# Weights bounded in pairs from the first block on, own scales for the first halves of the second sample, and more unread products ahead of the first waits

## The chip, the cores and the metric

The kernel runs on the 8 cores of one Trainium2 chip. Each core has four samples of 32 of its own, and there is no communication between cores. The time is the device time of the slowest core in microseconds (us). The profile is of one execution on its slowest core, core 2. The engines are TensorE (PE; its weight loads are PEld), VectorE (DVE), ScalarE (ACT), GpSimd (POOL) and SyncE (SP), which issues most of the transfers.

## The reference

```python
# x (32, 128, 2048): 32 samples, 128 channels, length 2048
h = conv1d(x, weight, groups=4, kernel 9, padding 4)   # out (n, c, l)
h = h + (cond_128 @ c_weight.T)[:, :, None] + bias[None, :, None]
y = h @ W_base.T + b_base                              # W_base 2048 x 2048
z = h @ A[active].T                                    # 4 experts of rank 8
alpha = softmax(log(prior[active] + 1e-12) + h @ router_W.T + router_b)
out = x + y + sum_e alpha_e * (z_e @ B_e.T) * 2.0
```

Everything is float32. The length 2048 is the contracted dimension of the large product.

## The kernel before

TensorE multiplies 16-bit floats. Each float32 operand is therefore scaled by a power of two and split into a high half (written by ScalarE) and a low half (VectorE: scaled value minus the high half). A product is three matmuls: high x high, high x low, low x high. The power of two comes from a bound on the operand, found on the chip, and that takes a fixed chain over four engines:

1. ScalarE sums the absolute values of a tile (sum_x, sum_w; sum_abs, L528).
2. VectorE spreads the sums (spread: a transpose at L791 and a reduce at L792) and counts up the semaphore ready.
3. TensorE multiplies by ones (bound, L1288 to L1290), so that each partition has the result, and counts up bounded.
4. VectorE reads it (take, L781), makes the scale (scale, L785) and for weights its inverse (L781 again). scale_x and scale_w do this.
5. ScalarE makes the high half (high_x L552, high_w L573), VectorE the low half (low_x L830, low_w L866), and TensorE may start.

The work of one core: 16 conv tiles n, four for each sample t. Tiles 0 and 1 are multiplied in float32 without a split (conv_whole, L1331). The others take three parts of 8 matmuls (conv_part, L1307: "high", "taps" with the low half of the taps T, "rest" with the low half of x). Tiles come in steps: STEPS = (0), (1), (2,3), (4,5), (6,7), (8,9) ... (14,15), so step 2 is the second half of sample 0 and steps 3 and 4 are sample 1. The result lies in four banks of C. VectorE adds the context term and rescales (stage, L838; needs the scale of the sample, scale_h), ScalarE writes the high half h (high_h, L556), VectorE the low half (low_h, L844).

The large product goes by blocks W0 to W15 of 128 output rows, each in two halves of 1024. The units are (W0 to W4 with samples 0 and 1), (W0 to W4 with samples 2 and 3), (W5 to W7 with all four): units 0 to 12. A unit has three parts of 16 matmuls for two samples: high h with each half of the weights (L1393 with the high and L1397 with the low half), and low h (L1412). Its first part waits for the weights' low half and for the elimination of the unit two back, which uses the same bank (leave, L966 and L972 on VectorE). Blocks 8 to 15 go in pairs with a scheme of seven products for a pair of blocks (product, L1493 to L1495). Their weights share a bound for two blocks.

The order of all queues is written out by hand: one list of calls for each of ScalarE, VectorE and TensorE, and each engine works through its own in that order. A call that waits holds up all calls behind it. scale_h(t) is a chain of small ops on VectorE: hb, hi, hsc, hu, then the scaled context (L821) and the factor of the conv result (L824, L826). Before each of the first bounds TensorE does some products that nobody reads (warm, L1316): 8, 9 and 2 of them.

The weights lie in four slots of raw. The load of block b waits for the low halves of block b-4.

Of the kernel before, what the change touches and what calls it, by code (L numbers as in the profile page):

```python
# [7 lines left out]
ALU = mybir.AluOpType  # L8
# [8 lines left out]
P = 128  # L17
# [57 lines left out]
BC, BX, BS, BW, BA, BZ, BQ = 0, 1, 3, 7, 23, 26, 30  # L75
NBOUND = 34

def adaln_ffn(nc, xc, xr, tconv, ctx_w, cw, wt, ar, loraB, b_base, active, out):
    with ExitStack() as ctx:
# [131 lines left out]
        x_scale = sem("x_scale")  # L211
        x_hi = [sem(f"x_hi{s}") for s in range(NSTEP)]
# [124 lines left out]
        def xcol(s):  # L337
            return s if s < 3 else 2 + STEPS[s][0] // 4
# [118 lines left out]
        def _(pool):  # L457
# [15 lines left out]

            def number_rows():
# [29 lines left out]
            spread_cond()  # L504
            number_rows()
# [13 lines left out]
        def _(act):  # L519
# [143 lines left out]
            sum_w(0)
            high_x(5)
# [106 lines left out]
        def _(dve):  # L771
# [866 lines left out]
```

## Time and profile before

| | |
|---|---|
| median of 3 runs | 216.16 us (215.87 to 216.64) |
| profiled execution | 216.21 us |
| its span on core 2, first to last instruction | 214.4 us |
| spans of the 8 cores | 213.4 to 214.4 us |
| TensorE busy | 203.8 us (95%), 1937 matmuls |
| TensorE weight loads | 168.0 us (78%) |
| VectorE busy | 182.4 us (85%), 386 instructions |
| ScalarE busy | 152.0 us (71%), 219 instructions |
| GpSimd busy | 26.3 us (12%) |
| transfers | 35.5 MB, mean 166 GB/s |
| granted clock of TensorE | 1.0 in all 40 slices |

The 1.8 us between the span and the time of the execution lie around the program. Times in the trace are us from the span's start. Matmuls overlap: their start-to-start distance is shorter than the length that is shown for one.

### The profile page before, as it was taken

The numbers are of one execution on the slowest core, as the hardware profiler recorded it, in microseconds if no ns is written. First come the engines' busy times: TensorE is split into PE (matmuls) and PEld (weight loads), VectorE is DVE, ScalarE is ACT, GpSimd is POOL, SyncE is SP. The second block draws the span as 40 slices with busy tenths as digits, with TensorE's granted clock in tenths as the row PEclk, the third lists the DMA queues.
The fourth block names the chain that finished last, engine by engine and source line by source line (L and its number), as shares of the span: only waits on it lengthen the run. The fifth ranks groups of instructions, "written<-read, shape, count | busy, mean of one in ns | idle before, by whom it ended". The sixth has DMA issues, their size and how long they took to land.

```text
span 214.4 us, 4909 instructions; the slowest of 8 cores (213.4 to 214.4 us)
## 1 busy us (share of the span) xinstructions
PE 203.8 (95%) x1937; PEld 168.0 (78%) x1937; DVE 182.4 (85%) x386; ACT 152.0 (71%) x219; POOL 26.3 (12%) x39
## 2 busy tenths in 40 slices
PE   1997899989999999999999999999999999999994
PEld 1886899879899889998544444788888888888894
DVE  6569999999999979998699988899989989991084
ACT  2568989999999996471167699899569958921400
POOL 4000006860000000000004004101000300110200
PEclk9999999999999999999999999999999999999999
DMA  5999996549966300734455988995894550091083
GB/s 107 281 330 331 335 307 232 121 172 270 269 218 200 142 3 0 248 50 197 132 165 107 294 197 106 244 262 141 117 290 162 54 131 13 0 144 56 0 101 98
DMA packets 11781, 35.53 MB, mean 166 GB/s; under 512 B 1616, under 2 KB 2384, under 8 KB 9616
## 3 DMA queue, kind: packets, MB, share of 16 engines
q1 hardware_dynamic: 9216, 30.34, 46.2%
q0 software_dynamic: 2256, 4.76, 14.7%
q8 instruction: 15, 0.25, 0.5%
q10 hardware_dynamic: 288, 0.13, 0.2%
q14 instruction: 6, 0.05, 0.1%
HBM read 27.36 MB, written 7.86 MB: 164 GB/s over the span
## 4 chain that ended last, share of the span: by engine, by line
PE 81%; DVE 11%; issue 6%; POOL 1%; ACT 1%; POOLq 0%; DVEq 0%
PE Y L1412 12%; PE Y L1393 12%; PE Y L1397 12%; PE Y L1495 6%; PE Y L1493 6%; PE Y L1494 6%; PE C L1307 4%; PE C L1493 3%; PE C L1495 3%; PE C L1494 3%; PE C L1331 2%; DVE W L866 2%; DVE xh L830 2%; DVE xf L838 2%; PE C L1423 2%
## 5 line engine op out<-in xcount | busy, mean ns | idle before, releaser
L1393 PE MATMUL Y<-h,W 128*128 128x256 f16 (+1 forms) x208 | 55.3, 297 | 0.9 <-DVE W L866 0.9
L1397 PE MATMUL Y<-h,W 128*128 128x256 f16 (+1 forms) x208 | 55.3, 296 | 0.0
L528 ACT ACTIVATE junk<-raw 128x2048 bf16<-128x2048 f32 x16 | 30.5, 1909 | 0.7 <-DMA raw<-wt 0.5
L1307 PE MATMUL C<-T,xh 128*128 128x256 f16 (+1 forms) x336 | 29.0, 246 | 1.5 <-ACT xh L552 0.9
L1412 PE MATMUL Y<-h,W 128*128 128x256 f16 (+1 forms) x208 | 29.9, 297 | 0.0
L502 POOL DMA_DIRECT2D out<-T x14 | 12.1, 864 | 144.7 <-ACT T L604 132.9
L1307 PEld LDWEIGHTS C<-T,xh 128*128 128x128 f16 x336 | 26.2, 98 | 3.9 <-issue 1.2
L1393 PEld LDWEIGHTS Y<-h,W 128*128 128x128 f16 x208 | 20.2, 97 | 7.9 <-DVE W L866 1.1
L1412 PEld LDWEIGHTS Y<-h,W 128*128 128x128 f16 x208 | 20.0, 98 | 7.4
L1397 PEld LDWEIGHTS Y<-h,W 128*128 128x128 f16 x208 | 20.3, 97 | 6.7
L1493 PE MATMUL Y<-xf,W 128*128 128x256 f16 x88 | 24.0, 273 | 0.0
L1494 PE MATMUL Y<-xf,W 128*128 128x256 f16 x88 | 24.0, 272 | 0.0
L1495 PE MATMUL Y<-xf,W 128*128 128x256 f16 x88 | 24.0, 272 | 0.0
L872 DVE SCALAR_TENSOR_TENSOR W<-raw,ws,W 128x1024 f16<-128x1024 f32 x16 | 20.4, 1279 | 0.7 <-ACT W L581 0.7
L866 DVE SCALAR_TENSOR_TENSOR W<-raw,ws,W 128x1024 f16<-128x1024 f32 x16 | 20.4, 1278 | 0.3 <-ACT W L573 0.2
L581 ACT ACTIVATE W<-raw,ws 128x1024 f16<-128x1024 f32 x16 | 17.7, 1152 | 3.2 <-DVE ws L785 3.1
L573 ACT ACTIVATE W<-raw,ws 128x1024 f16<-128x1024 f32 x16 | 18.2, 1138 | 0.5 <-DVE ws L785 0.5
L604 ACT ACTIVATE T<-C,linv 128x128 f32<-128x128 f32 x56 | 15.2, 387 | 1.6 <-PE C L1423 1.1
L596 ACT COPY cx<-Y 128x256 f32<-128x256 f32 x11 | 4.1, 369 | 14.7 <-PE Y L1495 14.3
L528 ACT ACTIVATE junk<-xf 128x1032 bf16<-128x1032 f32 (+1 forms) x8 | 8.0, 1001 | 5.6 <-DMA xf<-xc 5.4
L612 ACT ACTIVATE xres<-xres,biasT 128x512 f32<-128x512 f32 x16 | 11.0, 732 | 0.0
L972 DVE SCALAR_TENSOR_TENSOR xres<-Y,yinv,xres 128x128 f32<-128x128 f32 x32 | 9.5, 346 | 1.7 <-PE Y L1412 1.3
(213 smaller groups left out, 470.9 us busy)
## 6 DMA issues: line engine op xcount, KB each, us to landing
raw<-wt SPq DMA_DIRECT2D x16, 1024.0 KB, 8.0
xres<-xr SPq DMA_DIRECT2D x16, 256.0 KB, 6.2
out<-xres SPq DMA_DIRECT2D x15, 256.0 KB, 3.2
xf<-xc SPq DMA_DIRECT2D x7, 516.0 KB, 11.4
out<-T POOLq DMA_DIRECT2D x14, 256.0 KB, 5.5
T<-tconv SPq DMA_DIRECT2D x2, 384.0 KB, 7.4
xf<-xc SPq DMA_DIRECT2D x2, 258.0 KB, 6.7
cw_sb<-cw SPq DMA_DIRECT2D x1, 144.0 KB, 2.7
```

The costliest lines, as they stand in the source:

```text
L528: nc.scalar.activation(junk[:, 0:n], x, ACT.Abs, scale=times, accum_out=col).then_inc(x_sum, 1)
L573: nc.scalar.activation(w16(2 * b + half, 0), raw_half(b, half), ACT.Copy, scale=ws[:, b:b + 1]).then_inc(w_hi, 1)
L581: nc.scalar.activation(w16(half_no(j, k), 0), pair_half(j, k), ACT.Copy, scale=ws[:, b:b + 1]).then_inc(w_hi, 1)
L866: nc.vector.scalar_tensor_tensor(out=w16(no, 1), in0=raw_half(b, half), scalar=ws[:, b:b + 1], in1=w16(no, 0), op0=ALU.mult, op1=ALU.subtr ...
L872: nc.vector.scalar_tensor_tensor(out=w16(no, 1), in0=pair_half(j, k), scalar=ws[:, b:b + 1], in1=w16(no, 0), op0=ALU.mult, op1=ALU.subtrac ...
L1307: mm = nc.tensor.matmul(o[:, lo:hi_, :], x[:, gi, j:j + 2 * P - 1:2], T16[:, wp, g, s * P:s * P + (hi_ - lo) * CG], start=first and gi == ...
L1393: nc.tensor.matmul(o, w0, hh, start=kb == 0, stop=False)
L1397: nc.tensor.matmul(o, w1, hh, start=False, stop=False)
L1412: my = nc.tensor.matmul(o, w16(2 * b + kb // HKB, 0)[:, kb % HKB * P:(kb % HKB + 1) * P], hl, start=False, stop=kb == KB - 1)
L1493: nc.tensor.matmul(o, w0, high, start=first and r == 0, stop=False, skip_group_check=not first)
L1494: nc.tensor.matmul(o, w1, high, start=False, stop=False, skip_group_check=not first)
L1495: mp = nc.tensor.matmul(o, w0, low, start=False, stop=r == R - 1, skip_group_check=not first)
```

## The change

Four things change.

Weight blocks 0 to 7 get one bound for two blocks, as blocks 8 to 15 have it already: spread_w(0), scale_w(0) and bound("w0") serve W0 and W1, and so on. w1, w3, w5 and w7 drop out of all lists. A pair's bound needs the sums of both blocks.

The places of the remaining bounds in TensorE's order change. w0 stood inside conv(8) and w1 inside conv(9); now w0 stands between conv(10) and conv(9). w2 was inside unit 1 and w3 inside conv(15); now w2 is inside conv(15). w4 was inside unit 2 (and w5 inside unit 4); now w4 stands between conv(14) and unit 3. w6 and w7 were around unit 5's second part; now w6 is behind it.

Steps 3 and 4, the two halves of sample 1, get bounds and scales of their own (x3, x4) where there was one bound (s1) for both. Each can be split as soon as its own sum is there. scale_h(0) and scale_h(1) are divided: the chain up to hsc and hu stays on VectorE (know_h), and the ops that scale the context and the factor are GpSimd's. stage of samples 0 and 1 waits for a new semaphore, h_scale.

The unread products: 22 before bound("c"), 9 behind it (8 before), 11 behind bound("q") (9) and 4 behind bound("x1") (2).

The lists of ScalarE, VectorE and TensorE are put in a new order around this. The diff, cut, with its indentation shortened:

```diff
@@ -344,18 +348,18 @@
...
-READY = ["c", "q", "x1", "x0", "x2", "s1", "s2", "w0", "w1", "s3", "w2", "w3", "w4", "w5", "ab", "w6", "w7", "w8", "z"]
-SUMMED = ["c", "q", "x1", "x2", "x0", "s1", "s2", "w0", "w1", "s3", "w2", "w3", "w4", "ab", "w5", "w6", "w7", "w8", "z"]
-TAKEN = ["c", "q", "x1", "x2", "x0", "s1", "s2", "w0", "w1", "s3", "w2", "w3", "w4", "ab", "w5", "w6", "w7", "w8", "z"]
-SUMS = ["x1", "ctx", "x2", "s1a", "s1b", "s2a", "s2b", "w0", "w1", "s3b", "w2", "s3a", "w3", "w4", "w5", "b", "w6", "w7",
+READY = ["c", "q", "x1", "x2", "x0", "x3", "x4", "s2", "w0", "s3", "w2", "w4", "ab", "w6", "w8", "z"]
+SUMMED = ["c", "q", "x1", "x2", "x0", "x3", "x4", "s2", "w0", "s3", "w2", "w4", "ab", "w6", "w8", "z"]
+TAKEN = ["c", "q", "x1", "x2", "x0", "x3", "x4", "s2", "w0", "s3", "w2", "w4", "ab", "w6", "w8", "z"]
+SUMS = ["x1", "ctx", "x2", "x3", "x4", "s2a", "s2b", "w0", "w1", "s3b", "w2", "s3a", "w3", "w4", "w5", "b", "w6", "w7",
         "w8", "w9"]
...
-BEFORE_Z = 17
-
-PAIRED = range(NB, NOB, 2)
+BEFORE_Z = 14
+
+PAIRED = range(0, NOB, 2)
 PAIRS = [f"w{b}" for b in PAIRED]
-READY, SUMMED, TAKEN = READY + PAIRS[1:], SUMMED + PAIRS[1:], TAKEN + PAIRS[1:]
+READY, SUMMED, TAKEN = READY + PAIRS[NB // 2 + 1:], SUMMED + PAIRS[NB // 2 + 1:], TAKEN + PAIRS[NB // 2 + 1:]
 R_AT = {k: i + 1 for i, k in enumerate(READY)}
...
@@ -471,6 +476,17 @@
...
+    def scale_h(t):
+
+        pool.wait_ge(h_known, t + 1)
+        nc.gpsimd.tensor_scalar(ctxs[:, t, :], ctxb[:, t, :], hsc[:, t:t + 1], None, ALU.mult)
+        cols = H_COLS[t]
+        if t == 0:
+
+            nc.gpsimd.tensor_copy(usc[:, 0:2], hsc[:, 0:1].to_broadcast([P, 2]))
+            cols = slice(2, 3)
+        nc.gpsimd.tensor_scalar(usc[:, cols], xu[:, cols], cu[:, 1:2], hsc[:, t:t + 1], ALU.mult, ALU.mult).then_inc(h_scale, 1)
+
...
@@ -531,7 +549,7 @@
...
         t, q = divmod(a, 4)
-        key, item, col = (f"x{a}", BX + s, 0) if t == 0 else (f"s{t}" + "ab"[q // 2], BS + t, q // 2)
+        key, item, col = (f"x{s}", BX + s, 0) if t < 2 else (f"s{t}" + "ab"[q // 2], BX + 3 + t, q // 2)
         sum_abs(key, slots(xf, XF, s).rearrange("p a b -> p (a b)"), (b - a) * 2 * XW, bt[:, item, col:col + 1])
...
@@ -568,12 +586,12 @@
...
     def high_w(b, half):
-        act.wait_ge(w_scale, b + 1)
+        act.wait_ge(w_scale, b // 2 + 1)
         slot_free(2 * b + half)
-        nc.scalar.activation(w16(2 * b + half, 0), raw_half(b, half), ACT.Copy, scale=ws[:, b:b + 1]).then_inc(w_hi, 1)
+        nc.scalar.activation(w16(2 * b + half, 0), raw_half(b, half), ACT.Copy, scale=ws[:, b // 2 * 2:b // 2 * 2 + 1]).then_inc(w_hi, 1)
     def high_p(j, k):
-        act.wait_ge(w_scale, NB + j + 1)
+        act.wait_ge(w_scale, NB // 2 + j + 1)
         if k in (S1, S2, S4, S3):
@@ -649,19 +667,19 @@
...
     sum_x(2)
+    high_x(2)
     high_t(1)
-    high_x(2)
     sum_x(3)
     sum_x(4)
+    high_x(3)
+    high_x(4)
     sum_x(5)
-    high_x(3)
     sum_x(6)
-    high_x(4)
     high_h(1)
+    sum_w(0)
+    high_x(5)
     high_h(0)
     high_h(2)
-    sum_w(0)
-    high_x(5)
     high_h(3)
@@ -805,25 +823,25 @@
...
-    def scale_h(t):
-        cols = slice(0, 3) if t == 0 else slice(2 + t, 3 + t)
-        dve.wait_ge(x_scale, X_AT[f"s{t}"] if t else max(X_AT[k] for k in ("x0", "x1", "x2")))
+    def know_h(t):
+        cols = H_COLS[t]
+        dve.wait_ge(x_scale, X_AT[f"s{t}"] if t > 1 else max(X_AT[k] for k in (("x0", "x1", "x2"), ("x3", "x4"))[t]))
         link(invert(xu[:, cols], xs[:, cols]))
         bound = xu[:, cols]
-        if t == 0:
+        if t < 2:
             link(nc.vector.tensor_reduce(ht[:, :], xu[:, cols], AX.X, ALU.add))
...
         link(scale(hsc[:, t:t + 1], hi[:, t:t + 1]))
-        invert(hu[:, t:t + 1], hsc[:, t:t + 1])
+        invert(hu[:, t:t + 1], hsc[:, t:t + 1]).then_inc(h_known, 1)
+
+    def scale_h(t):
+
+        know_h(t)
         nc.vector.tensor_scalar(ctxs[:, t, :], ctxb[:, t, :], hsc[:, t:t + 1], None, ALU.mult)
-        if t == 0:
-
-            nc.vector.tensor_copy(usc[:, 0:2], hsc[:, 0:1].to_broadcast([P, 2]))
-            cols = slice(2, 3)
-        link(nc.vector.tensor_scalar(usc[:, cols], xu[:, cols], cu[:, 1:2], hsc[:, t:t + 1], ALU.mult, ALU.mult))
+        link(nc.vector.tensor_scalar(usc[:, H_COLS[t]], xu[:, H_COLS[t]], cu[:, 1:2], hsc[:, t:t + 1], ALU.mult, ALU.mult))
@@ -833,6 +851,8 @@
...
         t, gp = a // 4, a % 4 // 2
+        if t < 2:
+            dve.wait_ge(h_scale, t + 1)
         for n in range(a // 2 * 2, b):
@@ -849,21 +869,21 @@
...
     def spread_w(b):
-        dve.wait_ge(x_sum, 1 + A_AT[f"w{b + 1 if b in PAIRED else b}"])
+        dve.wait_ge(x_sum, 1 + A_AT[f"w{b + 1}"])
         spread(f"w{b}")
...
         scale(ws[:, c], wi[:, c]).then_inc(w_scale, 1)
-        dve.wait_ge(w_scale, b + 1 if b < NB else NB + (b - NB) // 2 + 1)
+        dve.wait_ge(w_scale, b // 2 + 1)
         link(invert(wu[:, c], ws[:, c]))
...
     def low_w(b, half):
-        dve.wait_ge(w_scale, b + 1)
+        dve.wait_ge(w_scale, b // 2 + 1)
         dve.wait_ge(w_hi, 2 * b + half + 1)
         no = 2 * b + half
-        nc.vector.scalar_tensor_tensor(out=w16(no, 1), in0=raw_half(b, half), scalar=ws[:, b:b + 1], in1=w16(no, 0),
+        nc.vector.scalar_tensor_tensor(out=w16(no, 1), in0=raw_half(b, half), scalar=ws[:, b // 2 * 2:b // 2 * 2 + 1], in1=w16(no, 0),
                                        op0=ALU.mult, op1=ALU.subtract).then_inc(w_lo, 1)
...
@@ -1126,58 +1146,55 @@
...
     scale_x("x1")
     low_t(0)
+    spread_x("x2")
     bound_x0()
-    spread_x("x2")
     scale_x("x2")
     scale_x("x0")
+    know_h(0)
+    low_x(2)
+    spread_x("x3")
     low_t(1)
-    low_x(2)
-    scale_h(0)
-    spread_x("s1")
+    scale_x("x3")
+    spread_x("x4")
     stage(1)
-    scale_x("s1")
+    scale_x("x4")
+    low_x(3)
     stage(0)
-    scale_h(1)
-    low_x(3)
+    know_h(1)
     stage(2)
     low_x(4)
     spread_x("s2")
     low_h(1)
-    low_h(0)
     scale_x("s2")
     stage(3)
     low_x(5)
-    spread_w(0)
     stage(4)
     low_x(6)
+    low_h(0)
+    spread_w(0)
     low_h(2)
     scale_w(0)
-    spread_w(1)
+    low_w(0, 0)
+    low_w(0, 1)
     low_h(3)
-    low_w(0, 0)
     low_h(4)
-    low_w(0, 1)
-    scale_w(1)
     scale_h(2)
     low_w(1, 0)
     spread_x("s3")
+    low_w(1, 1)
+    stage(6)
+    scale_x("s3")
     spread_w(2)
-    stage(6)
-    low_w(1, 1)
-    scale_x("s3")
-    spread_w(3)
     stage(5)
+    low_x(8)
     scale_w(2)
-    low_x(8)
     low_x(7)
     low_w(2, 0)
     leave(0)
-    spread_w(4)
     low_w(2, 1)
-    scale_w(3)
     leave(1)
     bound_a()
-    spread_w(5)
+    spread_w(4)
     low_w(3, 0)
     scale_w(4)
@@ -1191,18 +1208,15 @@
...
     leave(3)
     stage(7)
+    low_h(8)
     spread_w(6)
-    low_h(8)
-    spread_w(7)
     low_h(7)
     scale_ab()
-    scale_w(5)
     leave(4)
     bias_logits()
-    scale_w(6)
     low_a()
     low_w(5, 0)
-    scale_w(7)
+    scale_w(6)
     leave(5)
     low_b()
@@ -1500,66 +1514,68 @@
...
             nc.tensor.transpose(Q[:, t * P:(t + 1) * P], zcat[:, t, :], ident[:, :]).then_inc(z_turned, 1)
+    pe.wait_ge(ones_made, 1)
+    warm(22)
     bound("c")
-    warm(8)
+    warm(9)
     context()
     bound("q")
-    warm(9)
+    warm(11)
     bound("x1")
-    warm(2)
+    warm(4)
     conv_whole(1)
-    conv_whole(0, between=("x2", "x0"))
-    conv(2)
+    bound("x2")
+    conv_whole(0, between=("x0",))
+    conv_part(2, "high")
     conv_part(3, "high")
-    bound("s1")
+    conv_part(2, "rest")
+    bound("x3")
+    conv_part(3, "rest")
+    conv_part(2, "taps")
+    bound("x4")
     conv_part(3, "taps")
-    conv_part(3, "rest")
     conv(5)
     conv(4)
     conv_part(7, "high")
+    conv_part(7, "taps")
     bound("s2")
-    conv_part(7, "taps")
     conv_part(7, "rest")
     conv(6, taps_last=True)
     conv_part(8, "high")
-    bound("w0")
     conv_part(8, "taps")
     conv_part(8, "rest")
     conv(11)
     conv(10)
+    bound("w0")
     conv_part(9, "high")
-    bound("w1")
     conv_part(9, "taps")
     conv_part(9, "rest")
     unit(0)
+    unit_part(1, 0)
     bound("s3")
-    unit_part(1, 0)
-    bound("w2")
     unit_part(1, 1)
     unit_part(1, 2)
     conv_part(15, "high")
-    bound("w3")
+    bound("w2")
     conv_part(15, "rest")
     conv_part(15, "taps")
...
     unit_part(2, 0)
     unit_part(2, 1)
-    bound("w4")
     unit_part(2, 2)
     conv(14)
+    bound("w4")
     unit(3)
     conv_part(13, "high")
...
     conv_part(13, "taps")
     unit_part(4, 0)
-    bound("w5")
     unit_part(4, 1)
     unit_part(4, 2)
     unit_part(5, 0)
+    unit_part(5, 1)
     bound("w6")
-    unit_part(5, 1)
-    bound("w7")
     unit_part(5, 2)
     unit(6)
...
```

## Rows read from the trace of the kernel before

**Rows 1.** Waits of all engines: who waited for whom, total us, times, longest.

```profile
PE Y L1393 <- DVE W L866: 0.9, 1, 0.9
ACT junk L528 <- DMA raw<-wt: 0.5, 1, 0.5
```

**Rows 2.** TensorE in order of time, 0 to 50 us: start, length, line, tiles.

```profile
4.00 1.01 PE L1316 MATMUL Y<-ones 128*128 128x128 bf16 x8
5.74 2.08 PE L1296 MATMUL Y<-ctx_in,cx 128*128 128x128 f32 x8 [0.72 <-POOL cx L472]
...
9.15 4.51 PE L1331 MATMUL C<-T,xf 128*128 128x256 f32 x24
...
30.22 6.10 PE L1307 MATMUL C<-T,xh 128*128 128x256 f16 x72
36.16 0.17 PE L1290 MATMUL E_<-bm,ones 128*128 128x1 bf16 x1
...
37.50 0.27 PE L1393 MATMUL Y<-h,W 128*128 128x256 f16 x1
...
41.00 1.91 PE L1412 MATMUL Y<-h,W 128*128 128x256 f16 x16
...
45.59 0.28 PE L1393 MATMUL Y<-h,W 128*128 128x256 f16 x1 [0.91 <-DVE W L866]
```

**Rows 3.** TensorE in order of time, 50 to 75 us.

```profile
53.09 0.27 PE L1393 MATMUL Y<-h,W 128*128 128x256 f16 x1
...
56.58 0.17 PE L1290 MATMUL E_<-bm,ones 128*128 128x1 bf16 x1
...
62.08 0.27 PE L1393 MATMUL Y<-h,W 128*128 128x256 f16 x1
...
72.84 0.27 PE L1393 MATMUL Y<-h,W 128*128 128x256 f16 x1
```

**Rows 4.** VectorE in order of time, 33 to 70 us.

```profile
33.34 0.15 DVE L781 TENSOR_SCALAR wi<-Z 128x1 int32<-128x1 int32 x1
...
33.90 0.21 DVE L791 STREAM_TRANSPOSE btT<-bt 128x32 f32<-128x32 f32 x1
...
34.25 1.23 DVE L844 TENSOR_TENSOR h<-xf,h 128x1024 f16<-128x1024 f32 x1
35.39 1.28 DVE L866 SCALAR_TENSOR_TENSOR W<-raw,ws,W 128x1024 f16<-128x1024 f32 x1
...
39.48 0.15 DVE L781 TENSOR_SCALAR xu<-xs 128x1 int32<-128x1 int32 x1
...
40.98 1.28 DVE L866 SCALAR_TENSOR_TENSOR W<-raw,ws,W 128x1024 f16<-128x1024 f32 x1
...
51.69 0.61 DVE L972 SCALAR_TENSOR_TENSOR xres<-Y,yinv,xres 128x128 f32<-128x128 f32 x2
...
68.84 1.28 DVE L838 SCALAR_TENSOR_TENSOR xf<-C,usc,cx 128x1024 f32<-128x1024 f32 x1
```

**Rows 5.** ScalarE in order of time, 7 to 71 us.

```profile
7.76 0.19 ACT L528 ACTIVATION_READ_ACCUMULATOR junk<-xf 128x1 f32 x1
...
10.28 1.06 ACT L528 ACTIVATE junk<-xf 128x1032 bf16<-128x1032 f32 x1 [0.46 <-DMA xf<-xc]
...
29.78 1.16 ACT L552 ACTIVATE xh<-xf,xs 128x1032 f16<-128x1032 f32 x1 [0.46 <-PE C L1307]
...
36.85 1.90 ACT L528 ACTIVATE junk<-raw 128x2048 bf16<-128x2048 f32 x1
...
69.24 1.28 ACT L633 ACT_TABLE_LOAD   x1
...
70.65 1.03 ACT L556 CAST h<-xf 128x1024 f16<-128x1024 f32 x1
```

**Rows 6.** GpSimd in order of time, 34 to 46 us.

```profile
34.56 1.05 POOL L482 TENSOR_SCALAR arf<-actf,pcol 128x4 f32<-128x4 f32 x1
...
43.15 2.60 POOL L493 TENSOR_SCALAR brf<-actf,pmask,brf 128x1 f32<-128x1 f32 x4
```

More of the change, by code:

```diff
@@ L73 @@
 STEP_OF = {n: i for i, (a, b) in enumerate(STEPS) for n in range(a, b)}
-BC, BX, BS, BW, BA, BZ, BQ = 0, 1, 3, 7, 23, 26, 30
-NBOUND = 34
+BC, BX, BW, BA, BZ, BQ = 0, 1, 8, 24, 27, 31
+NBOUND = 35
 def adaln_ffn(nc, xc, xr, tconv, ctx_w, cw, wt, ar, loraB, b_base, active, out):
@@ L211, in adaln_ffn @@
         x_scale = sem("x_scale")
+        h_known = sem("h_known")
+        h_scale = sem("h_scale")
         x_hi = [sem(f"x_hi{s}") for s in range(NSTEP)]
@@ L337, in xcol @@
         def xcol(s):
-            return s if s < 3 else 2 + STEPS[s][0] // 4
+            return s if s < 5 else 3 + STEPS[s][0] // 4
+        H_COLS = (slice(0, 3), slice(3, 5), slice(5, 6), slice(6, 7))
         def rows(b):
@@ L366, in adaln_ffn @@
         B_PREV = {k: ([j for j in SUMMED[:i] if B_BANK[j] == B_BANK[k]] or [None])[-1] for i, k in enumerate(SUMMED)}
-        COLUMNS = {"c": (BC, 1), "x0": (BX, 1), "x1": (BX + 1, 1), "x2": (BX + 2, 1), "q": (BQ, 4), "ab": (BA, 3), "z": (BZ, NT)}
-        COLUMNS.update({f"s{t}": (BS + t, 1) for t in range(1, NT)})
-        COLUMNS.update({f"w{b}": (BW + b, 2 if b in PAIRED else 1) for b in range(NOB)})
+        COLUMNS = {"c": (BC, 1), "q": (BQ, 4), "ab": (BA, 3), "z": (BZ, NT)}
+        COLUMNS.update({f"x{s}": (BX + s, 1) for s in range(5)})
+        COLUMNS.update({f"s{t}": (BX + 3 + t, 1) for t in range(2, NT)})
+        COLUMNS.update({f"w{b}": (BW + b, 2) for b in PAIRED})
         ADDED = (NOB - 2, NOB - 1)
@@ L504, in _ @@
             spread_cond()
+            for t in range(2):
+                scale_h(t)
             number_rows()
@@ L547, in high_x @@
                 a, b = STEPS[s]
-                act.wait_ge(x_scale, X_AT[f"x{a}" if a < 4 else f"s{a // 4}"])
+                act.wait_ge(x_scale, X_AT[f"x{s}" if a < 8 else f"s{a // 4}"])
                 for n in range(a, b):
@@ L965, in leave @@
                 b, ts = UNITS[u]
-                nc.vector.tensor_scalar(yinv[:, b, ts[0]:ts[1]], hu[:, ts[0]:ts[1]], wu[:, b:b + 1], 0.25, ALU.mult, ALU.mult).then_inc(y_undo, 1)
+                nc.vector.tensor_scalar(yinv[:, b, ts[0]:ts[1]], hu[:, ts[0]:ts[1]], wu[:, b // 2 * 2:b // 2 * 2 + 1], 0.25, ALU.mult, ALU.mult).then_inc(y_undo, 1)
                 dve.wait_ge(y_undo, u + 1)
@@ L1585, in _ @@
                     if k == A11 and j < NPAIR - 1:
-                        bound(PAIRS[j + 1])
+                        bound(PAIRS[NB // 2 + j + 1])
                     if j and k in (A11, S1):
```

## The prediction, on record before the change was run

> **What bounds the kernel now.** I read the waits first, then TensorE's queue in order of time, then VectorE's and ScalarE's queues beside it. The longest waits of the span belong to engines that are ahead. TensorE is busy for 203.8 of 214.4 us, and after 45.59 us its queue has no gap. Its last wait is 0.9 us for a low half of weights [rows 1]. A change in the first 75 us therefore reaches the end one for one, if the later waits keep their slack. They have it for weights: unit 5, at 72.84, uses W0 again, whose low half was made from 35.39 on [rows 3, 4]. The three queues are tight only in the early part. Transfers are not the limit there: ScalarE waits for a weight transfer once, for 0.5 us [rows 1].
>
> So the question is when TensorE comes to a few marks: unit 0 at 37.50, the second half of unit 1 at 45.59, unit 2 at 53.09, the second half of unit 3 at 62.08 and unit 5 at 72.84 [rows 2, 3]. I walk all three queues in their new order, with the prices below.
>
> **Prices (start to start, back to back).** VectorE: a weight half or an x step to its low part 1.20 (1.28 busy, 0.08 of it overlaps the next); low_h 1.14; stage 1.20 (half-size 0.65); a spread 0.35; scale_w 0.56 (three small ops, 33.34 to 33.90); scale_h 1.50 (39.48 to 40.98), of which know_h is 1.14; a two-sample leave 0.8 (0.61 and a small op ahead of it) [rows 4]. ScalarE: high_w and high_x 1.05 (1.16 busy), sum of one x step 1.05 to 1.23 (1.06 and the 0.19 of its read-out), sum of a weight block 1.90, high_h 0.95 [rows 5]. TensorE: a part of a conv (8 matmuls) 0.66, from 72 matmuls between 30.22 and 36.16; a part of a unit (16 matmuls) 1.75, the 1.91 of the row less the tail of its last matmul [rows 2]. Handing over costs 0.04 to 0.05; from the bound's matmul to VectorE's reading of it is 0.27.
>
> **Removed.** Four weight bounds less on VectorE: 4 x (0.35 + 0.56) = 3.6 us. Six small ops of scale_h move to GpSimd: 0.7 us. Added: one more x bound, 0.6, and one reduce, 0.2. VectorE has 3.5 us less to do. That pays only where VectorE is what TensorE waits for with work in hand.
>
> **Up to the bound of W0.** The extra warming matmuls take 22 x 0.107 = 2.35 us (a spacing of 128 columns at 1.2 GHz, as in the first row of rows 2: eight in 1.01 with the last one's tail) from 1.04 us, before the first bound at 3.95, so they delay nothing. They may raise the clock earlier, which would halve the 2.1 us of the context products. What that can give is bounded: x1's sum comes at 7.95 [rows 5], so the first conv starts at 8.75 instead of 9.15 [rows 2]. It then ends at 11.45, but x2's sum, which starts at 10.28 [rows 5], makes the bound of x2 ready only at 11.92. TensorE waits, and conv_whole(0) ends at 14.9 against 15.1 before. I count nothing for it (bounds: 0.25 lost if the clock stays low, since four 0.107 matmuls stand where two stood; 0.2 gained).
>
> From there VectorE sets the pace. It waits for x0's bound behind the first half of conv_whole(0), at 13.42 + 0.27, and has finished know_h(0) at 15.24. Then, packed: low_x(2) 1.20, spread 0.35, low_t 0.94, scale 0.27, spread 0.35, stage(1) 0.65, scale 0.27, low_x(3) 1.20, stage(0) 0.65, know_h(1) 1.14, stage(2) 1.20, low_x(4) 1.20, spread s2 0.35, low_h(1) 0.60, scale 0.27. That is 10.64, so s2's scale is known at 26.0. ScalarE then does high_x(5) 1.05, high_h(0) 0.51, high_h(2) and high_h(3) 0.95 each, and begins high_x(6) at 29.5. Before it began at 29.78 [rows 5], because then only one high_h stood between. TensorE is through conv(8) at 29.8 and waits for it to 30.7; conv(11) and conv(10) end at 34.6. The same point before is one part ahead of the bound at 36.16, at 35.50 [rows 2]. The lead is 0.9 us. Its bounds: 0, if the queues lose as much again; 2.8, if TensorE never waits from 14.95 on (9 convs x 1.97 = 17.7, so 32.7).
>
> **Units 0 and 1.** The bound of W0 now stands at that point, call it B, and both halves of W0 hang on it. Its cover is conv(9), 3 x 0.66 + 0.03 = 2.0 us. The answer takes: VectorE reads at B + 0.27, scale out 0.61, high_w 0.65 to 1.80, low_w 1.84 to 3.12. Unit 0 starts at B + 3.17: 1.17 lost. Next, ScalarE does sum_x(8) and high_w(0,1) until 3.89, low_w ends at 5.21, TensorE wants it at 4.92: 0.34 lost. VectorE does low_h(3) and low_h(4) only then, until 7.49; unit 0's third part wants them at 7.01: 0.53 lost. scale_h(2) 1.50 and low_w(1,0) 1.28 end at 10.19; wanted at 9.28: 0.96 lost. Together 3.0. Before, this stretch lost 1.04, the 0.9 of [rows 1] with the tail of a matmul. Net +1.9, less the lead of 0.9: the second half of unit 1 starts at B + 12.02 = 46.6 against 45.59, +1.05.
>
> **Unit 2.** VectorE's queue runs dry at 50.5 and waits for the bound of W2, which TensorE reaches at 50.83, behind conv(15)'s first part. From 51.10: scale_w 0.56, low_x(7) 1.20, low_w(2,0) 1.20, leave(0) 0.8, so y is free for unit 2 at 54.9. TensorE is there at 54.3. Unit 2 starts at 54.98 against 53.09 [rows 3]: +1.9.
>
> **Units 3 to 5.** high_w(2,1) stands behind sum_w(4): another 0.2 at unit 2's second half. TensorE ends conv(14) at 62.42, and only there comes the bound of W4, which before was done inside unit 2, at 56.58 [rows 3]. On VectorE, scale_w(4) stands ahead of low_w(3,1), so everything behind it waits: read at 62.69, scale 0.56, low_w(3,1) to 64.53. Unit 3's second half wants it at 64.2: 0.4 lost, start 64.6 against 62.08: +2.5. Queued behind it are leave(2) 0.8, low_w(4,0) 1.20, scale_h(3) 1.44, spread 0.48, low_w(4,1) 1.20, two low_h 2.27: stage(8) runs from 71.8 to 73.1, where before stage(7), which follows it, began at 68.84 [rows 4]. ScalarE then has high_h(8) 1.06, the table load 1.28 and the log 0.12 ahead of high_h(7), which ends at 76.6; before it began at 70.65 [rows 5]. Unit 5 wants it at 75.3 and starts at 76.7: 1.4 lost, against 72.84 +3.9.
>
> Behind unit 5 I find slack for all of VectorE's lag, so nothing is added or given back. Against the profiled execution's own 216.21 (0.05 over the median shown): 216.2 + 3.9 = **220.1 us**.
>
> **GpSimd's part.** The trace has small GpSimd ops of 0.33 to 0.34 us, but 1.05 us for one at 34.56, which ends 0.13 after VectorE's low_h of 34.25 does; in a row of four, three short ones pass beside a stage, and the last takes 1.29 beside a low_w (2.60 in total) [rows 4, 6]. So its ops wait for VectorE's ops on two SBUF tiles. scale_h(0)'s three ops start at 15.3, behind low_x(2) to 16.5 and perhaps low_t to 17.8: done by 18.0, and stage(1) wants them at 18.3. Covered. If all three are held, 3 x 1.29 = 3.9, stage(1) is 0.9 late, and so is everything behind it.
>
> The Trainium skill's page SBUF — State Buffer, section Who interferes with whom, says that a VectorE instruction with two SBUF inputs contends with a GpSimd instruction that reads SBUF, and that whoever comes second is fully blocked. The rows agree with it [rows 6]. By that rule, moving these ops to GpSimd costs up to a VectorE instruction each.
>
> **Rivals.**
> (a) Faster: the 3.5 us taken from VectorE are what counts. TensorE runs from 14.95 without waiting, B = 32.7, and the answers to the paired bounds lie behind other work: 216.2 - 2.8 - 1.0 = 212.4. It decides if the answer to W0's bound takes less than conv(9)'s 2.0 us. For it: VectorE is busy nearly throughout. Against: the 3.17 is made of four durations of this trace. Even at B = 32.7 the chain behind it leaves +2.0.
> (b) No change: lead 2 us instead of 0.9, later marks with their old slack: 216.2 to 216.8.
> (c) Slower, but less: the low_w and y waits come as above, while VectorE's order around W4's bound costs nothing at unit 5, or the lead is 2.8: 217.5 to 218.7.
> (d) GpSimd late, by the rows of group 6: 220.1 + 0.9 = 221.0. The page's rule gives this one too.
>
> **Chances.** Forecast (218.8 to 220.8) 0.6, (c) 0.18, (d) 0.1, (b) 0.05, (a) 0.07. The range leaves out (a), (b) and the far ends of the rest: 217.5 to 221.5. About 0.3% is what a measurement of this kernel tells from no change. Faster 0.07, same 0.05, slower 0.88.
>
> **What would show it.** Unit 0 about 3.2 us behind the bound of W0, with TensorE idle ahead of it; VectorE idle for over 1 us ahead of the small op that reads W4's bound, and a gap on TensorE in unit 3; unit 5 waiting for ScalarE's high_h. Wrong: unit 0 right behind conv(9), no idle time of VectorE at the two bounds, or x3 and x4 scales late.

## The result and the profile after

The kernel after takes 220.99 us (median of 6 runs, 220.50 us and more), the one before in the same session 216.40 us. One run of each took 253 us, in that of after with the four cores of one die at a granted clock of 0.82; the medians here and in experiments 2, 4 and 6 count one such run, the ratios leave them out. The ratio is 1.0189, 95% interval 1.0152 to 1.0226: **slower by 1.9%**. The two medians, 2.1% apart, lie within it. Forecast: 220.1 us, 217.5 to 221.5, slower with a chance of 0.88. The profiled execution of after took 221.08 us, with a span of 219.3 us on its slowest core, core 1.

The head of the profile's page after the change (busy us, share, instructions). TensorE is busy for 2.9 us more than core 2 was before. The 27 additional unread products make 2.0 us of it (4.49 against 2.51 us); the rest was not separated. VectorE has 20 instructions less and is busy for 2.5 us less.

```profile
span 219.3 us, 4942 instructions; the slowest of 8 cores (217.3 to 219.3 us)
PE 206.7 (94%) x1965; PEld 168.5 (77%) x1965; DVE 179.9 (82%) x366; ACT 151.9 (69%) x219; POOL 30.5 (14%) x44
```

The waits after the change, all engines, as in [rows 1]: engine, line, tile, who released it; total us, times, longest. Before, TensorE waited once from unit 0 to unit 5, for 0.9 us. Now VectorE waits 2.2 us for W4's bound (L1302), and TensorE waits for weights, ahead of unit 5 (the "issue" row, to which the profile gives no cause), for y and for low h.

```profile
DVE W L886 <- ACT W L591: 2.8, 4, 1.1
DVE wi L799 <- PE Z L1302: 2.2, 1, 2.2
PE Y L1407 <- DVE W L886: 2.0, 3, 1.1
DVE wi L799 <- PE E_ L1302: 1.7, 3, 0.8
PE Y L1407 <- issue: 1.4, 1, 1.4
PE C L1321 <- ACT xh L570: 0.8, 1, 0.8
PE Y L1407 <- DVE xres L992: 0.5, 1, 0.5
PE Y L1426 <- DVE h L864: 0.4, 1, 0.4
```

TensorE in order of time, core 1, the answer to [rows 2, 3] (start, length, tiles, idle before). In brackets stand the gaps. The first conv starts at 8.16 on this core. Core 2 of before had 9.15, but the medians over the cores are 8.35 and 8.43, so most of that difference lies between the cores. TensorE then waits 0.94 us at x2's bound. From 34.80, W0's bound, to unit 0 at 38.10 it is 3.3 us.

```profile
1.04 2.53 PE L1330 MATMUL Y<-ones 128*128 128x128 bf16 x22 [1.04 <-DVE ones L1127]
...
4.99 1.16 PE L1310 MATMUL Y<-ctx_in,cx 128*128 128x128 f32 x8 [0.27 <-POOL cx L477]
...
8.16 2.89 PE L1345 MATMUL C<-T,xf 128*128 128x256 f32 x16
11.99 0.18 PE L1304 MATMUL Z<-bm,ones 128*128 128x1 bf16 x1 [0.94 <-DVE bm L810]
...
30.81 4.12 PE L1321 MATMUL C<-T,xh 128*128 128x256 f16 x48 [0.78 <-ACT xh L570]
...
34.80 0.16 PE L1302 MATMUL E_<-bm,ones 128*128 128x1 bf16 x1
34.82 2.14 PE L1321 MATMUL C<-T,xh 128*128 128x256 f16 x24
38.10 0.27 PE L1407 MATMUL Y<-h,W 128*128 128x256 f16 x1 [1.15 <-DVE W L886]
...
45.00 0.28 PE L1407 MATMUL Y<-h,W 128*128 128x256 f16 x1 [0.66 <-DVE W L886]
...
55.06 0.28 PE L1407 MATMUL Y<-h,W 128*128 128x256 f16 x1 [0.49 <-DVE xres L992]
...
62.59 0.16 PE L1302 MATMUL Z<-bm,ones 128*128 128x1 bf16 x1
...
64.72 0.28 PE L1407 MATMUL Y<-h,W 128*128 128x256 f16 x1 [0.19 <-DVE W L886]
...
77.02 0.27 PE L1407 MATMUL Y<-h,W 128*128 128x256 f16 x1 [1.39 <-issue]
```

VectorE and ScalarE around the two bounds (same core). The read of W0's bound comes 0.21 us behind the bound. ScalarE makes the first high half from 35.39 to 36.54, and only then can VectorE make the low half: it has no other work in these 1.13 us. In the second block, high_h(8) at 73.33, the table load, the log and high_h(7) at 75.79 follow each other without a gap; high_h(7) ends at 76.8 and unit 5 starts at 77.02.

```profile
35.01 0.16 DVE L799 TENSOR_SCALAR wi<-E_ 128x1 int32<-128x1 int32 x1 [0.78 <-PE E_ L1302]
...
36.67 1.29 DVE L886 SCALAR_TENSOR_TENSOR W<-raw,ws,W 128x1024 f16<-128x1024 f32 x1 [1.13 <-ACT W L591]
...
62.80 0.16 DVE L799 TENSOR_SCALAR wi<-Z 128x1 int32<-128x1 int32 x1 [2.24 <-PE Z L1302]
```

```profile
73.33 1.03 ACT L574 CAST h<-xf 128x1024 f16<-128x1024 f32 x1
74.38 1.28 ACT L651 ACT_TABLE_LOAD   x1
75.67 0.21 ACT L651 ACTIVATE pri<-pri 128x4 f32<-128x4 f32 x1
75.79 1.03 ACT L574 CAST h<-xf 128x1024 f16<-128x1024 f32 x1
```

Since cores differ by some tenths, the steps are compared by the median over the 8 cores of each profiled execution. "1b" is the second half of unit 1, "3b" that of unit 3, and the last row is the start of the last matmul. All values are us from the span's start.

| mark | before | after | change | forecast |
|---|---|---|---|---|
| conv(10) ends | 34.83 | 34.47 | -0.36 | -0.9 |
| unit 0 | 36.84 | 37.81 | +0.97 | +0.3 |
| 1b | 44.86 | 46.47 | +1.61 | +1.05 |
| unit 2 | 52.34 | 54.74 | +2.40 | +1.9 |
| 3b | 61.34 | 64.39 | +3.05 | +2.5 |
| unit 5 | 72.10 | 76.65 | +4.55 | +3.9 |
| last matmul | 210.57 | 215.11 | +4.54 | +3.9 |

The median core's span grows by less, from 213.65 to 217.80 us (+4.15), which fits the ratio (1.9% of 216.40 is 4.1 us). Behind the last matmul some 0.4 us less pass than before; the cause of that is open.

### The profile page after: what moved, and what is told of

Read it like the earlier page. It is cut to its first block, busy times and chain, and to the rows that moved or that the text cites. A ratio compares the mean times of both kernels' runs of the same rounds, so it can differ in the third digit from the quotient of the medians.

```text
span 219.3 us, 4942 instructions; the slowest of 8 cores (217.3 to 219.3 us)
## 1 busy us (share of the span) xinstructions
PE 206.7 (94%) x1965; PEld 168.5 (77%) x1965; DVE 179.9 (82%) x366; ACT 151.9 (69%) x219; POOL 30.5 (14%) x44
## 4 chain that ended last, share of the span: by engine, by line
PE 50%; issue 14%; DVE 14%; DMA 13%; ACT 7%; POOL 1%; SPq 1%; DVEq 0%; POOLq 0%; ACTq 0%
PE Y L1426 6%; DMA out<-T 5%; PE C L1321 5%; PE Y L1407 5%; PE Y L1507 5%; PE Y L1411 5%; PE Y L1509 5%; PE Y L1508 5%; DMA out<-xres 4%; DMA xf<-xc 4%; DVE W L886 2%; PE C L1507 2%; PE C L1509 2%; PE C L1508 2%; ACT junk L546 2%
## 5 line engine op out<-in xcount | busy, mean ns | idle before, releaser
L1407 PE MATMUL Y<-h,W 128*128 128x256 f16 (+1 forms) x208 | 55.5, 297 | 4.0 <-DVE W L886 2.0
L518 POOL DMA_DIRECT2D out<-T x14 | 12.1, 863 | 148.8 <-ACT T L622 138.3
L1407 PEld LDWEIGHTS Y<-h,W 128*128 128x128 f16 x208 | 20.3, 97 | 12.5 <-issue 2.9
L570 ACT ACTIVATE xh<-xf,xs 128x1032 f16<-128x1032 f32 x7 | 8.0, 1154 | 4.4 <-DVE xs L803 4.1
## 6 DMA issues: line engine op xcount, KB each, us to landing
xf<-xc SPq DMA_DIRECT2D x7, 516.0 KB, 10.9
```

The lines of the kernel that those rows point to most:

```text
L1407: nc.tensor.matmul(o, w0, hh, start=kb == 0, stop=False)
```

## The experiments

Marks below are such medians over 8 cores, each of one execution. Unit 5 is the most telling: from there to the last matmul the median core took 138.5 us in all 14 profiled executions. A ratio is to the kernel before, on the same chip. The experiments ran on four chips (1 to 4, 5 to 8, 9 and 10, 11 and 12), but the marks of before are from the first session alone, and marks differ by some tenths where nothing was changed: conv(2) starts at 14.58 in after, at 14.90 in experiment 1 and at 14.23 in experiment 6. A difference of a single mark below some 0.4 us tells nothing by itself, and the length of a stretch says more than the mark at its end.

**1. W4's bound a conv earlier.** After, with:

```diff
-conv(14)
 bound("w4")
+conv(14)
 unit(3)
```

> The changed kernel with one line moved: the bound of W4 stands ahead of conv(14) instead of behind it. My theory: VectorE's wait of 2.2 us for this bound shrinks to about 0.3, all that is queued behind it (low_w(3,1) to stage(8)) comes about 2 us earlier, the gaps of TensorE at unit 3's second half (0.4) and at unit 5 (1.4) vanish, and unit 5 starts near 74.9 instead of 76.6: 1.5 to 1.8 us less than the changed kernel. Rival: the table load and sums in ScalarE's queue, or VectorE's work as such, hold unit 5, and the time stays within 0.5 us.

219.49 us, ratio 1.0101 (1.0061 to 1.0142). Unit 5 at 75.11 is 1.5 us earlier than in after, though unit 0, ahead of the edit, was 0.3 late in this execution. The stretch from unit 0 to unit 5 is 1.9 us shorter (36.97 against 38.84), and so much, 0.9%, lies between the ratios too. On its slowest core TensorE has no gap left between unit 2 and unit 5: the row "PE Y L1407 <- issue 1.4" is gone. So the gap at unit 5, which looks like one of ScalarE's order, was VectorE's 2.2 us at the bound, passed down the queues.

**2. The paired bounds alone**, in before (the bounds w0 to w7, their places and the orders around them as in after, the rest as it was; cut):

```diff
-PAIRED = range(NB, NOB, 2)
+PAIRED = range(0, NOB, 2)
...
 conv(10)
+bound("w0")
 conv_part(9, "high")
-bound("w1")
```

> The kernel before with only the paired weight bounds and their new places and orders; x bounds, scale_h and unread products as before. My theory: the whole loss is here, so unit 0 starts 3.2 us behind the bound of W0, and the time is 4 to 5 us over the kernel before, like the changed kernel or up to 0.7 slower. Rival: the x bounds, the GpSimd ops or the unread products cost part of it; then this one is clearly (over 1 us) faster than the changed kernel.

222.53 us, ratio 1.0222 (1.0169 to 1.0275). Unit 5 at 77.16: +5.06. From conv(10)'s end to unit 5 it takes 42.15 us, as in after (42.17); before took 37.27. The pairs, with the places and orders that came with them, are enough for the whole loss. This run does not separate the pairing from the places; experiments 1, 5 and 7 move places alone.

**3. All but the pairs**: after, with single bounds for W0 to W7, in the places of before (cut):

```diff
-PAIRED = range(0, NOB, 2)
+PAIRED = range(NB, NOB, 2)
...
 conv_part(8, "high")
+bound("w0")
```

> The changed kernel with the weight bounds single again, at the places and in the orders of the kernel before; own x3 and x4 scales, GpSimd's part of scale_h and the unread products stay. My theory: conv(10) ends at about 34.7, unit 0 starts right behind conv(9) at 36.8, and the time is 0 to 1 us below the kernel before. Rival: the early part loses too (GpSimd's ops or the wait for x2's bound), and the time is over 0.5 us above the kernel before.

216.67 us, ratio 0.9973 (0.9944 to 1.0003). The times, which are the slowest core's, are not behind before's. On the median core of the profiled execution, however, unit 5 stands at 73.16 us, 1.1 us behind before's. From conv(10)'s end to unit 5 it takes 38.32 us (after 42.17, before 37.27): unit 0 starts 0.35 later than right behind conv(9), where the expectation had it, and the weights of units 0 and 1 cost another 0.7. Without the pairs most of the loss is gone, and the gain that was expected did not come.

**4. The unread products alone**, in before:

```diff
+pe.wait_ge(ones_made, 1)
+warm(22)
 bound("c")
-warm(8)
+warm(9)
```

(And 11 and 4 behind the next two bounds, instead of 9 and 2.)

> The kernel before with only the unread products of the change (22, 9, 11, 4). My theory when I predicted: the gain of about 1 us in the context products ends in the wait for x2's sum, so within 0.3 us. Second possibility, seen in the trace of the changed kernel, where the first conv starts at 8.16 instead of 9.15: here the bounds of x2 and x0 stand behind the first half of conv_whole(0) and not ahead of it, so they come up to 0.9 us earlier than at 13.5, and 0.4 to 0.9 us reaches the end.

216.85 us, ratio 0.9974 (0.9948 to 1.0000). Unit 5 at 72.38 (before 72.10). Nothing is gained on the median core; the second possibility missed.

**5. W0's bound two parts of a conv earlier**, in after:

```diff
-conv(10)
+conv_part(10, "high")
 bound("w0")
+conv_part(10, "taps")
+conv_part(10, "rest")
```

(scale_w(0) also ahead of low_h(2) on VectorE.)

> The changed kernel with the bound of W0 behind conv(10)'s first part instead of behind conv(10), and on VectorE scale_w(0) ahead of low_h(2). Nothing else moves. My theory: the answer takes the same 3.2 us but now has 3.3 us of conv work over it, so unit 0 starts right behind conv(9) and everything behind it comes 1.2 to 1.7 us earlier; conv(10) to unit 5 shrinks from 42.2 us to 40.3 to 41. Rival: the low halves of h and ScalarE's sums set the pace of units 0 and 1, then under 0.5 us comes back.

219.07 us, ratio 1.0138 (1.0068 to 1.0208). Unit 0 at 36.43 (after 37.81), unit 5 at 75.25: 1.4 us given back, about what the bound was moved (two parts of 0.66). From conv(9)'s start to unit 0 it takes 2.0 us, conv(9)'s own length, where after took 3.3. So the cover that was added came back one for one, until the gap was closed. What the small op on VectorE adds was not tried by itself.

**6. high_x(6) ahead of high_h(3)** in ScalarE's queue, in after:

```diff
 high_h(2)
-high_h(3)
 high_x(6)
+high_h(3)
```

> The changed kernel with high_x(6) ahead of high_h(3) in ScalarE's list, so only two high_h stand between it and high_x(5). My theory: the lead that the own scales of the second sample bring was lost in this place. TensorE's wait of 0.8 us ahead of conv(11) vanishes, conv(10) ends about 0.8 earlier, and since all later marks hang on the bound behind it, the time falls by 0.7 to 0.9 us. Rival: W1's sum, which the pair's bound also needs and which ends at 32.5 either way, takes the place of the wait; then nothing is gained.

219.59 us, ratio 1.0146 (1.0067 to 1.0224). Conv(10) ends at 33.11 instead of 34.47, unit 5 at 75.38. This execution was already 0.4 ahead at conv(8), in front of the edit; from conv(8) to conv(11) it takes 1.98 us instead of 2.92. So the 0.78 us at 30.81 was the order of one cast, worth 0.9 us. Counted from conv(2) to the end of conv(10), before took 20.1 us, after 20.0 and this one 18.9: of the 1.2 us that the changes ahead of W0's bound give with this cast moved, 1.0 lay behind it.

**7. Experiments 1, 5 and 6 together**, and W2's bound ahead of conv(15) (W0's bound one part later than in 5):

```diff
+bound("w2")
 conv_part(15, "high")
-bound("w2")
```

> The changed kernel with the bounds of W0, W2 and W4 each some work earlier (W0 behind conv(10)'s second part, W2 ahead of conv(15), W4 ahead of conv(14)), scale_w(0) ahead of low_h(2) and high_x(6) ahead of high_h(3). My theory: the gains of these moves nearly add up (1.3 + 0.8 + 1.9 + 0.5), so the time comes within 0.5 us of the kernel before, from either side: the paired bounds cost by where they stand, not by being paired. Rival: with pairs both blocks' sums must be there first, and 1.5 us or more of loss stay.

216.65 us, ratio 1.0001 (0.9966 to 1.0036). Unit 5 at 72.37. With the pairs kept, moving calls within the queues takes the whole loss of time away. The stretch from conv(10)'s end to unit 5 is still 1.9 us longer than before's (39.2 against 37.3); conv(10) ends 1.7 us earlier and pays for it. What it still waits for, on its slowest core:

```profile
DVE wi L799 <- PE E_ L1302: 2.0, 4, 0.6
PE Y L1407 <- DVE W L886: 1.1, 2, 0.6
PE Y L1407 <- issue: 0.7, 1, 0.7
PE Y L1426 <- DVE h L864: 0.4, 1, 0.4
```

Whether the rest is a price of pairing as such, and whether the lead at conv(10) comes from VectorE's saved work, no run separates.

**8. GpSimd's part undone**: after, with the scaling ops of scale_h(0) and scale_h(1) back on VectorE:

```diff
-know_h(0)
+scale_h(0)
...
-know_h(1)
+scale_h(1)
```

> The changed kernel with the ops of scale_h(0) and scale_h(1) back on VectorE. My theory: VectorE is packed from 15 to 26 us, so these ops (0.4 and 0.36) come into its chain, s2's scale, high_x(6) and the bound of W0 come 0.8 us later, and the time rises by 0.6 to 0.9 us over the changed kernel. Rival: GpSimd's ops, of 2.7 us for the first sample because they wait for VectorE's two-input ops, hold stage(1), so taking them away costs nothing or gains up to 0.3.

222.08 us, ratio 1.0274 (1.0197 to 1.0350), against after's 1.0189. Conv(10) ends at 35.37 (after 34.47), unit 5 at 77.54 (76.65): by the marks the move to GpSimd is worth 0.9 us; between the ratios lie 0.85% or 1.8 us, with intervals that overlap.

**9. A hybrid** of what had paid (cut): single bounds for W0 and W1, pairs from W2 on, every bound ahead of other work, x2's and x0's bounds between the halves of conv_whole(0), high_x(6) first.

```diff
-PAIRED = range(0, NOB, 2)
+PAIRED = range(2, NOB, 2)
...
 conv_part(8, "taps")
+bound("w0")
...
 conv_part(9, "high")
+bound("w1")
```

> Meant to beat both. Single bounds for W0 and W1 (W0's inside conv(8), W1's inside conv(9)), pairs from W2 on, with W2's bound inside unit 1 and W4's inside unit 2; own x3 and x4 scales, GpSimd's part of scale_h and the unread products stay; high_x(6) ahead of high_h(3); the bounds of x2 and x0 between the halves of conv_whole(0) as before, so that TensorE does not wait 0.9 us for x2's bound. My theory: with three bound chains less, VectorE (2.7 us less work) is no longer what holds unit 2; conv(10) ends near 33, unit 0 starts right behind conv(9), unit 5 near 71 instead of 72.1, and the time is 0.7 to 1.5 us (0.3 to 0.7%) under the kernel before. Rival: TensorE then waits for leave(0) and the weights as before, and the time is within 0.3% of it.

Nine times: 214.97, 215.17, 215.50 and 215.82 us, and five of 219.34 to 220.63; the median is 219.34 against before's 217.63. The ratio of 0.9895 (0.9860 to 0.9931) is of the first group alone. The second group seems to be of the kernel's making, so that ratio alone would flatter it: before's runs beside it (216.15 to 218.44 us, and one of 252) have no such group, and in its profiled execution cores 3, 4 and 6 waited about 5 us on ScalarE for the gathered rows of loraB, the other five did not.

**10. Experiment 7, with the x bounds as in 9**:

```diff
-bound("x2")
-conv_whole(0, between=("x0",))
+conv_whole(0, between=("x2", "x0"))
```

> The kernel with all bounds ahead (e7) and, beside it, the bounds of x2 and x0 between the halves of conv_whole(0) and high_t(1) ahead of high_x(2), as in the kernel before. My theory: TensorE's wait of 0.9 us for x2's bound goes, know_h(0) and all behind it on VectorE come 0.7 us earlier, and the time falls 0.3 to 0.8 us below that of e7, to 0.2 to 0.4% under the kernel before. Rival: W1's sum and the later waits swallow it, and it stays at the time of e7.

217.20 us, ratio 0.9981 (0.9958 to 1.0005). Unit 5 at 72.56: no more than experiment 7.

**11 and 12. The hybrid's two groups**, on one chip. Number 11 is the hybrid with the sum over the gathered rows behind other sums, and the bound that uses it moved back with it; 12 is the hybrid again.

```diff
 high_w(4, 0)
-sum_b()
 high_w(4, 1)
 add_bias(3)
 sum_w(6)
 add_bias(4)
 sum_w(7)
+sum_b()
```

> The kernel of e9_hybrid with one step moved: ScalarE takes the sum over the gathered rows of loraB (2.1 us, with its read) behind the sums of W6 and W7, some 7 us later than in e9 where nothing is late; VectorE forms the columns for that bound behind stage(7), and TensorE takes the bound behind the first half of unit 4. Theory: e9's times fall in two groups because on some cores the gather lands after 64 us (12.1 us after its issue on core 3, which is itself 2.0 us later there, for GpSimd's four small steps ahead of it took 4.58 instead of 2.76 us) and stands in ScalarE's queue ahead of high_h(7), 5.4 us there. Then the step, now due at 66 us, finds its rows landed: all cores begin unit 5 at 71.9 to 72.4, all runs are at 215 to 216, ratio 0.989 to 0.994, and no time is above 218. Rival: another transfer (weights or the residual input, ahead of the sums of W6 and W7) is as late on those cores, and the two groups stay, at 215 and 219.5 to 220.5. Second rival: the later bound makes its own wait on every core (scale_ab and the halves of A and B behind it): 1 to 2 us, 216.5 to 217.5.

> The kernel of e9_hybrid once more, beside e11 on the same chip, to tell whether its two groups come again. Theory of the late gather: yes, 4 to 7 of 10 times at 219 to 221, the others at 215 to 216, and in the profile the cores that lost the time show ScalarE waiting for the gathered rows. Rival: the groups belonged to the other chip or the other call: all times within 1 us of 215.5.

Number 12: twelve times, six of 214.84 to 217.57 and six of 219.78 to 220.66 us, median 218.68 against 217.54 (ratio of the first group alone 0.9932, 0.9894 to 0.9969). The groups came again. Median core: unit 5 at 71.40, 0.7 ahead of before's. Of GpSimd in 12, first core 4, which lost the time, then core 5:

```profile
47.13 4.51 POOL L515 TENSOR_SCALAR brf<-actf,pmask,brf 128x1 f32<-128x1 f32 x4
51.71 0.19 POOL L516 CAST bri<-brf 128x1 int32<-128x1 f32 x1
52.17 1.64 POOL L517 DMA_INDIRECT wide<-loraB,bri  x1 [0.27 <-POOL bri L516]
```

```profile
45.69 1.66 POOL L515 TENSOR_SCALAR brf<-actf,pmask,brf 128x1 f32<-128x1 f32 x4
47.41 1.06 POOL L516 CAST bri<-brf 128x1 int32<-128x1 f32 x1
48.75 1.72 POOL L517 DMA_INDIRECT wide<-loraB,bri  x1 [0.27 <-POOL bri L516]
```

VectorE and ScalarE of core 4 (VectorE's first row is two low_x, packed; the second is low_w(2,0)):

```profile
47.27 2.52 DVE L854 SCALAR_TENSOR_TENSOR xh<-xf,xs,xh 128x1032 f16<-128x1032 f32 x2
49.71 1.27 DVE L892 SCALAR_TENSOR_TENSOR W<-raw,ws,W 128x1024 f16<-128x1024 f32 x1
```

```profile
63.87 1.91 ACT L641 ACTIVATE junk<-wide 96x2048 bf16<-96x2048 f32 x1 [4.96 <-DMA wide<-loraB,bri]
```

Four small GpSimd ops that start just before a packed row of three ops on VectorE are done only 0.7 us behind that row's end: 4.51 us instead of 1.66. The gather is issued at 52.17 instead of 48.75, and lands 11.7 us later instead of 7.1. In the 24 core traces of 9, 11 and 12 the line is sharp: the 19 gathers issued by 50.2 us landed 7 to 10.3 us later, the five issued at 51.9 to 52.2 took 10.9 to 12.1. What makes the late ones take longer in flight is open.

Number 11: 219.49 us in the median of all twelve (217.11 to 221.57), 0.9% over before's 217.54. The ratio of 1.0057 (1.0024 to 1.0089) leaves out its three longest, of 220.54 us and more, and so flatters it as in 9. Unit 5 at 73.94 on the median core. The wait for the gather is gone, but the sum now stands behind those of W6 and W7, which wait for their weights on all eight cores, 0.8 to 3.4 us, and TensorE waits 0.7 to 3.3 us for the columns. The theory of this run missed; the second rival's mechanism came, with 2.5 us at unit 5 instead of 1 to 2. That the late gather makes the second group rests on the profiles, since no version took it away without a new wait.

No version here beats before by more than a measurement tells: numbers 3, 4 and 10 end at the edge (intervals to 1.0003, 1.0000 and 1.0005), the hybrid is ahead in its first group only.

## Why the prediction was right, step by step

**The verdict held.** Slower, with the loss in the places of the pair bounds. Experiment 2 has it with the pairs and their places alone, 3 loses most of it with them gone, and 1, 5 and 7 take it back by places while the pairs stay.

**Lead at W0's bound: mis-sized.** This is the term of the sum that was off: 0.9 forecast, 0.36 measured by the medians (0.16, counted from conv(2) on). The end of conv(10) itself was met (34.6 forecast, 34.47 median), and so was the wait of TensorE ahead of conv(11), 0.78 us against 0.9. What was off was the reference: 35.50 is core 2's, the slowest of before, where the median core stood at 34.83. Core 2 was 0.7 late already at the first conv (9.15, median 8.43), and from conv(2) to conv(9) it took 20.1 us, as six of the other seven cores did. One core's late start was taken for the kernel.

**Unit 0 at B + 3.17:** 3.34 by the medians, and 1.15 us of idle time against 1.17 forecast. **0.34, 0.53 and 0.96 lost:** core 1 has 0.2 for the low half of W0, 0.4 for low_h and 0.66 for low_w, each somewhat less than forecast; from unit 0 to 1b the medians give 8.66 against before's 8.02, +0.64 against +0.8. **Unit 2:** y was the last to come, 0.49 of wait against 0.7; the rise from 1b on is 0.79 against 0.85. **W4's bound:** forecast at 62.42 and read at 62.69, measured at 62.59 and 62.80; VectorE's wait of 2.24 us is the one that the prediction named. **3b:** 0.19 lost against 0.4. **Unit 5:** 1.39 lost against 1.4, for high_h(7), behind the table load as forecast; experiment 1 shows that W4's bound is behind it. Over the whole stretch from conv(10)'s end to unit 5 the medians give +4.90, the forecast +4.8. That the forecast change of 3.9 us comes so near the ratio's 4.1 is in part luck: at unit 5 the median core is 4.55 behind, mostly for the lead that was smaller, and the 0.4 us that are won back behind the last matmul were not forecast.

Core 2 of both executions, the core that the forecast was worked out on, shows it without the medians: unit 0, 1b, unit 2, 3b and unit 5 forecast at 37.8, 46.6, 54.98, 64.6 and 76.7, measured at 37.80, 46.45, 54.73, 64.38 and 76.61.

**Behind unit 5: nothing forecast, about 1 us came on single cores.** Core 2's span is 217.7 us, below the 218.3 that the forecast comes to, most of it the 0.4 us behind the last matmul; the slowest is core 1 with 219.3. On cores 1, 4 and 6 the stretch from pair 0 to pair 1 took 19.0 to 19.6 us, on the others 18.4. The chain of work that ended last has there, on core 1 as on 4 and 6, a transfer that adds to the output, then ScalarE's queue behind it, and at last TensorE's wait for a low half:

```profile
121.61 11.59 DMA out<-T
```

```profile
157.04 0.27 PE L1507 MATMUL Y<-xf,W 128*128 128x256 f16 x1 [0.66 <-DVE W L892]
```

This transfer takes 10.9 to 11.6 us on these three cores and 8.7 to 10.1 on the other five. That alone does not make the loss: in experiment 7, where unit 5 comes 4.3 us earlier, it takes 10.9 to 11.4 on four cores, and none loses time behind unit 5. Single cores of experiments 2, 4, 5, 8, 9, 10 and 12 have the loss too, and experiment 4 is before with other unread products, so it isn't the change's own; no run separates its cause. The profiled execution of before had none of it, and the forecast, built on that execution, had no term for it. It explains why the absolute time came out 0.9 above the forecast though core 2's marks were met.

**Unread products.** On after's core 1 the context products took 1.16 instead of 2.08 us [rows 2], but 1.70 to 2.08 on the other seven, so the halving that the prediction allowed for came on one core. There the wait at x2's bound took the gain: as forecast, nothing counted. Experiment 4 agrees.

**GpSimd's part: covered, as forecast**, with the ops done at 18.15 (forecast 18.0) and stage(1) at 18.33, with no idle time of VectorE ahead of it, on all eight cores:

```profile
15.43 1.58 POOL L482 TENSOR_SCALAR cx<-cx,hsc 128x128 f32<-128x128 f32 x1 [10.50 <-DVE hu L799]
16.98 0.86 POOL L486 COPY usc<-hsc 128x2 f32<-128x2 f32 x1
17.82 0.33 POOL L488 TENSOR_SCALAR usc<-xu,cu,hsc 128x1 f32<-128x1 f32 x1
```

Two of the three were held, the third was not: rival (d) would have needed all three. The cover is 0.18 us. In experiment 8 the same three took 0.28, 0.16 and 0.27 us on VectorE. The rule of the Trainium skill's page SBUF — State Buffer, section Who interferes with whom, that a GpSimd instruction which reads SBUF is blocked by a VectorE one with two SBUF inputs, fits the 1.58 and 0.86 here, and the four ops of 4.51 us in experiment 12.

**The rivals.** (a) fell: VectorE's 3.5 us did not pull the bounds ahead. (b) would have needed a lead of 2 us. (c) fell with the 1.39 us at unit 5. The lead that (a) counts on does exist, but as experiment 6 shows it lay behind one cast; and even with conv(10) ending at 33.11, near (a)'s 32.7, unit 5 is 3.3 us behind before's, as the prediction's argument against (a) had it.

## What to carry to other kernels

Count for a scale or a bound what its answer takes through all engines (here 3.3 us), and the work that lies between asking and using. Sharing a bound saves small ops, but both blocks' sums must be there first. Where a bound moves later with it, each us of missing cover was about a us of the kernel (experiments 1 and 5). Take the reference of a multi-core forecast from the median of the cores at each mark, and the slowest core's extra as a term of its own. Where the time of one kernel falls in two groups, look core by core for what was issued late: an order that is tuned to the last tenth can cost more in its unlucky runs than it gains in the others.

## What the runs showed of the hardware

One and the same row of four small GpSimd ops took 1.66 to 4.58 us on different cores of experiments 9, 11 and 12. In the longest it met a packed row of VectorE's ops, as shown above. A shift of 3.4 us in the issue of a gather became 8 us at its landing.

The unread products do not buy a fixed gain. The eight context products took 1.16 to 2.08 us on different cores of after. With the fewer unread products of before, the first 24 float32 matmuls took 4.28 to 5.14 us on before's 8 cores, but 6.47 and 6.53 on two cores of experiment 2, without a wait inside and at a granted clock of 1.00; 4.23 is the least seen:

```profile
8.64 6.47 PE L1323 MATMUL C<-T,xf 128*128 128x256 f32 x24 [0.42 <-DMA T<-tconv]
```

In the profiled executions of experiments 4 and 9 to 12, which have the longer rows of unread products, the same 24 took 4.23 to 4.99 us on all 40 cores, a wait of up to 0.5 us on some of them included. Two cores of eight against none of forty do not show that this is their doing: before's eight cores have none either, and it was not tried by itself.
